# Attention probabilities turned in 32x32 blocks by VectorE and moved to their places through a scratch in DRAM, in place of transposes on TensorE

## What was changed

The four TensorE transposes of a tile and the bank they wrote to are gone. VectorE turns a normalised tile in 32x32 blocks (`turn_blocks`) into a buffer `blocked`, in which the blocks of one half pair (4 tiles, 128x2048 fp32, 1 MB) stand ordered by partition. When the four tiles are there, one DMA stores the half pair to a scratch in DRAM (`sv`), and after it has landed four DMAs of 256 KB each read it back to the four groups of 32 partitions (`mv`), with the blocks in their places of the full transpose. `probs_hi` on ScalarE reads the tile from SBUF instead of PSUM, and `probs_lo` moves from VectorE to GpSimd and works in place. Of four normalisations GpSimd keeps three and ScalarE takes one (`anorm`). `weigh` reads its 256 columns as four pieces of 64. The scores have three banks instead of two, the first layer's solo bank becomes two, the copy `n_wide` is dropped (ScalarE reads the bank), and `turned`, `alpha` and `qk_pair` lose their second buffer. The plans of all engines and of the DMA queue are written anew. Left out of the diff below: most of the plans, the semaphores, and the same renamings in layer 0.

```diff
--- before.py
+++ after.py
...
-    "weigh scores turn turn",
-    "weigh k1 N scores",
-    "turn turn O0 O1",
...
+    "A3 scores k1",
+    "N weigh weigh",
+    "scores C0 scores",
...
-    "norm pair",
-    "norm norm",
...
+    "norm norm pair",
+    "norm norm lo",
+    "lo lo lo",
...
+    "mv",
+    "sv",
+    "mv",
...
-        alpha = sb("alpha", [P, 2, N])
+        alpha = sb("alpha", [P, N])
...
-        qk_pair = sb("qk_pair", [P, 2, 4, N], F32R)
+        qk_pair = sb("qk_pair", [P, 4, N], F32R)
         v_st = sb("v_st", [P, T, HEADS, 2 * DH], F32R)
         prob = sb("prob", [P, SLOTS, N])
-        probT = sb("probT", [P, HALVES, 2, T, 2 * P], F32R)
+        scratch = nc.dram_tensor("scratch", [4, P, 4 * N], F32, kind="Internal").ap()
+        blocked = sb("blocked", [P, 2, 4, T, 4, BLK])
+        turned_lo_prob = sb("turned_lo_prob", [P, 2, 4, T, P], F32R)
+        turned_hi_prob = sb("turned_hi_prob", [P, 4, T, P], F32R)
...
-        S_bank = [bank(f"S_bank{i}") for i in range(2)]
-        T_bank = [bank(f"T_bank{i}") for i in range(2)]
+        S_bank = [bank(f"S_bank{i}") for i in range(3)]
         O_bank = bank("O_bank")
         R_bank = [bank(f"R_bank{i}") for i in range(2)]
-        L_bank = bank("L_bank")
+        L_bank = [bank(f"L_bank{i}") for i in range(2)]
...
+        def moved(R, ph, d):
+
+            return p_moved[ph % 2][d], 16 * ((8 * R.k + ph) // 2 + 1)
+
+        def stored(R, ph):
+
+            return p_stored[ph % 2], 16 * ((8 * R.k + ph) // 2 + 1)
+
+        def prob_tile(s):
+
+            return prob[:, s % SLOTS, :]
...
+            def store_probs(R, ph):
+                if due(R.n(8, ph - 3)):
+                    for d in range(4):
+                        sp.wait_ge(*moved(R, ph - 4, d))
+                sp.wait_ge(p_turned, R.n(32, 4 * ph + 4))
+                sp.dma_start(scratch[ph % 4, :, :],
+                             blocked[:, ph % 2, :, :, :, :].rearrange("p d c j i -> p (d c j i)")).then_inc(p_stored[ph % 2], 16)
+
+            def load_probs(R, ph):
+                sp.wait_ge(*stored(R, ph))
+                by_key_block = scratch[ph % 4, :, :].rearrange("(a j) (d x) -> d j a x", a=4, d=4)
+                for d in range(4):
+                    sp.dma_start(turned_lo_prob[BLK * d:BLK * (d + 1), ph % 2, :, :, :].rearrange("p a c x -> p a (c x)").bitcast(F32),
+                                 by_key_block[d]).then_inc(moved(R, ph, d)[0], 16)
...
-            def turn_probs(R, s):
-                pe.wait_ge(p_norm, R.n(32, s + 1))
-                if due(R.n(16, s // 2)):
-                    pe.wait_ge(t_lo[s % 2], R.n(16, s // 2))
-                for c in range(T):
-                    last = pe.transpose(T_bank[s % 2][:, c * P:(c + 1) * P], prob[:, s % SLOTS, c * P:(c + 1) * P],
-                                        ident[:, :])
-                last.then_inc(t_mm, 1)
...
             def weigh(R, g):
-                pair, half, w = half_of(g)
-
-                pe.wait_ge(t_lo[w], R.n(16, 4 * pair + 2 * half + 2))
+                ph, w = g // 2, g % 2
+
+                pe.wait_ge(p_lo, R.n(32, 4 * ph + 4))
                 if g == 0:
                     pe.wait_ge(ring_done, R.ring("k1", -1))
                 if g == 8:
@@ -626,17 +663,17 @@
                     pe.wait_ge(o_sum, R.n(16, g))
                 todo = [(c, s) for c in range(T) for s in (HI, LO)]
                 for c, s in todo:
-                    last = pe.matmul(O_bank[:, o_cols(w)], v_st[:, c, (2 * pair + w) % HEADS, :],
-                                     probT[:, half_buffer(R, g), s, c, :], start=(c, s) == todo[0], stop=(c, s) == todo[-1])
+                    probs = (turned_hi_prob[:, :, c, DH * w:DH * (w + 1)],
+                             turned_lo_prob[:, ph % 2, :, c, DH * w:DH * (w + 1)])[s]
+                    last = pe.matmul(O_bank[:, o_cols(w)], v_st[:, c, (2 * (ph // 2) + w) % HEADS, :], probs,
+                                     start=(c, s) == todo[0], stop=(c, s) == todo[-1])
...
-            def probs_hi(R, s):
-                pair, t, w = tile_of(s)
-                g = 4 * pair + t // 2 * 2 + w
-                if t % 2 == 0 and due(R.n(16, g - HALVES + 1)):
-                    act.wait_ge(pv_mm, R.n(16, g - HALVES + 1))
-                act.wait_ge(t_mm, R.n(32, s + 1))
-                split_hi(probT[:, half_buffer(R, g), HI, :, (t % 2) * P:(t % 2 + 1) * P],
-                         T_bank[s % 2][:, :].rearrange("p (c q) -> p c q", c=T), t_hi)
+            def probs_hi(R, m):
+                ph, a = m // 4, m % 4
+                if a == 0 and due(R.n(16, 2 * ph)):
+                    act.wait_ge(pv_mm, R.n(16, 2 * ph))
+                if a == 0:
+                    for d in range(4):
+                        act.wait_ge(*moved(R, ph, d))
+                split_hi(turned_hi_prob[:, a, :, :], turned_lo_prob[:, ph % 2, a, :, :].bitcast(F32), p_hi)
+
+            def normalise_last(R, ph):
+                slot = (4 * ph + 3) % SLOTS
+                act.wait_ge(p_inv, R.n(32, 4 * ph + 4))
+                act.activation(prob[:, slot, :], prob[:, slot, :], ACT.Copy,
+                               scale=rsum[:, slot:slot + 1]).then_inc(p_norm_act, 1)
...
             def reduce_scores(R, s):
-
                 if due(R.n(32, s - SLOTS + 1)):
-                    dve.wait_ge(t_mm, R.n(32, s - SLOTS + 1))
+                    dve.wait_ge(p_turned, R.n(32, s - SLOTS + 1))
                 dve.wait_ge(s_mm, R.n(32, s + 1))
-                if not (R.prologue and s == 32):
-                    invert_sums(R, s - 1)
                 slot = s % SLOTS
-                dve.tensor_tensor_reduce(prob[:, slot, :], S_bank[s % 2][:, :], mask[:, s % 8 // 2, :], -SCALE, HUGE,
-                                         ALU.add, ALU.min, negmax[:, slot:slot + 1]).then_inc(s_red, 1)
+                dve.tensor_tensor_reduce(prob_tile(s), score_bank(R, s)[:, :], mask[:, s % 8 // 2, :], -SCALE,
+                                         HUGE, ALU.add, ALU.min, negmax[:, slot:slot + 1]).then_inc(s_red, 1)
 
             def invert_sums(R, s):
                 dve.wait_ge(p_exp, R.n(32, s + 1))
                 slot = s % SLOTS
                 dve.reciprocal(rsum[:, slot:slot + 1], psum_row[:, slot:slot + 1]).then_inc(p_inv, 1)
 
-            def probs_lo(R, s):
-                pair, t, w = tile_of(s)
-                buf = half_buffer(R, 4 * pair + t // 2 * 2 + w)
-                dve.wait_ge(t_hi, R.n(32, s + 1))
-                cols = slice((t % 2) * P, (t % 2 + 1) * P)
-                split_lo(probT[:, buf, LO, :, cols], T_bank[s % 2][:, :].rearrange("p (c q) -> p c q", c=T),
-                         probT[:, buf, HI, :, cols], t_lo[w])
+            def turn_blocks(R, s):
+                ph = s // 4
+                if s % 4 == 0 and due(R.n(8, ph - 1)):
+                    dve.wait_ge(*stored(R, ph - 2))
+                if s % 4 == 3:
+                    if due(R.n(16, 2 * ph - 2)):
+                        dve.wait_ge(pv_mm, R.n(16, 2 * ph - 2))
+                    dve.wait_ge(p_norm_act, R.n(8, ph + 1))
+                else:
+                    dve.wait_ge(p_norm_pool, R.n(24, 3 * ph + s % 4 + 1))
+                dve.transpose(blocked[:, ph % 2, :, :, 2 * (s % 2) + s % 4 // 2, :].rearrange("p d c i -> p c d i"),
+                              prob_tile(s).rearrange("p (c d i) -> p c d i", c=T, i=BLK)).then_inc(p_turned, 1)
...
-            def normalise(R, s):
+            def normalise(R, q):
+                s = q // 3 * 4 + q % 3
                 pool.wait_ge(p_inv, R.n(32, s + 1))
-                slot = s % SLOTS
-                pool.tensor_tensor(prob[:, slot, :], prob[:, slot, :], rsum[:, slot:slot + 1].to_broadcast([P, N]),
-                                   ALU.mult).then_inc(p_norm, 1)
+                pool.tensor_tensor(prob_tile(s), prob_tile(s),
+                                   rsum[:, s % SLOTS:s % SLOTS + 1].to_broadcast([P, N]),
+                                   ALU.mult).then_inc(p_norm_pool, 1)
+
+            def probs_lo(R, m):
+                ph, a = m // 4, m % 4
+                pool.wait_ge(p_hi, R.n(32, m + 1))
+                pool.tensor_tensor(turned_lo_prob[:, ph % 2, a, :, :], turned_lo_prob[:, ph % 2, a, :, :].bitcast(F32),
+                                   turned_hi_prob[:, a, :, :].bitcast(F32), ALU.subtract).then_inc(p_lo, 1)
```

More of the change, by code:

```diff
@@ L29 @@
 P = 128
+BLK = 32
 HEADS = 8
@@ L80 @@
+    "N weigh weigh",
+    "scores C0 scores",
+    "O0 O1 scores",
+    "O2 O3 weigh",
+    "weigh scores C1",
+    "q2 k2 weigh",
+    "D0 scores weigh",
+    "D1 scores C2",
+    "W0 W1 scores",
+    "W2 W3 D2",
+    "C3 weigh weigh",
+    "scores D3 q3",
+    "k3 weigh weigh",
+    "scores E0 E1",
+    "scores scores E2",
+    "V0 E3 V1",
+    "scores B0 weigh",
+    "weigh q4 k4",
+    "B1 scores weigh",
+    "weigh scores V2",
+    "V3 scores B2",
+    "q1 weigh weigh",
+    "B3",
 )
 SCALAR_PLAN = (
-    "hi hi exp lows",
@@ L83 @@
```

(139 more changed lines are left out.)

190 lines of the change are left out of this document (79 added, 111 removed).

## What the kernel has to compute

```python
# layer 0: x = layernorm(x + gnn(x)), one head, F1 = 256
h = x @ W
e = leaky_relu(h @ a[0] + (h @ a[1]).T, 0.2) + NEG * (1 - adj)
gnn = concatenate([softmax(e) @ h, h], -1)
# layer 1: x = layernorm(x + attention(x)), per head
q, k, v = split_heads(x @ Wq.T + bq), split_heads(x @ Wk.T + bk), split_heads(x @ Wv.T + bv)
scores = where(adj == 0, -inf, q @ k.T / sqrt(64))
out = softmax(scores) @ v
x = layernorm(x + merge_heads(out) @ Wo.T + bo)
```

## Baseline

| what | value |
|---|---|
| median of 3 runs | 3468.46 us (3467.27 to 3468.61) |
| the profiled execution, its own time | 3468.5 us |
| its span in the profile | 3466.6 us |
| TensorE busy | 3412.3 us (98%) |
| VectorE busy | 2688.1 us (78%) |
| ScalarE busy | 2510.2 us (72%) |
| GpSimd busy | 1616.8 us (47%) |
| granted TensorE clock, mean | 0.995 of full speed |
| TensorE, weighing (`O_bank<-probT,v_st`) | 4096 matmuls, 586.6 us busy |
| HBM traffic | 73.41 MB read, 33.55 MB written, 31 GB/s |

### Its profile

How to read it: one execution, slowest core, us unless ns; L and a number is a source line. 1 busy time by engine, 2 the same in 40 slices (tenths; PEclk the granted TensorE clock), 3 DMA queues, 4 the chain that set the end, 5 groups by cost and what they waited for, 6 DMA issues and landing times.

```text
span 3466.6 us, 65791 instructions
## 1 busy us (share of the span) xinstructions
PE 3412.3 (98%) x23168; PEld 2903.8 (84%) x23168; DVE 2688.1 (78%) x7607; ACT 2510.2 (72%) x5382; POOL 1616.8 (47%) x1542
## 2 busy tenths in 40 slices
PE   6999999999999999999999999999999999999998
PEld 5888888888888888888888888888888888888886
DVE  5787777877777877778777778777787777877776
ACT  4776777776777767777777777677777777777775
POOL 2544454445454444544454544445444454444443
PEclk8999999999999999999999999999999999999999
DMA  3000011000111010110001110001100011100100
GB/s 128 19 22 28 25 38 38 31 26 22 34 38 38 20 31 25 37 38 31 26 21 36 38 35 22 26 31 38 38 25 32 19 38 37 32 25 25 31 13 25
DMA packets 59652, 111.19 MB, mean 32 GB/s; under 512 B 6720, under 2 KB 7488, under 8 KB 59328
## 3 DMA queue, kind: packets, MB, share of 16 engines
q1 hardware_dynamic: 59328, 106.99, 9.6%
HBM read 73.41 MB, written 33.55 MB: 31 GB/s over the span
## 4 chain that ended last, share of the span: by engine, by line
PE 97%; DVE 1%; ACT 1%; issue 0%; DMA 0%; POOL 0%; SPq 0%; ACTq 0%; DVEq 0%; POOLq 0%
PE R_bank L541 47%; PE O_bank L629 14%; PE T_bank L613 14%; PE S_bank L603 13%; PE L_bank L541 5%; PE L_bank L532 3%; PE L_bank L556 0%; DMA prob<-WkT 0%; POOL turned L985 0%; DVE prob L900 0%; PE O_bank L541 0%; DMA alpha<-a 0%; ACT tokens L674 0%; DVE n_wide L946 0%; ACT prob L734 0%
## 5 line engine op out<-in xcount | busy, mean ns | idle before, releaser
L965 POOL TENSOR_TENSOR prob<-prob,rsum 128x512 f32<-128x512 f32 x1024 | 1059.5, 1041 | 1309.3 <-DVE rsum L906 1307.4
L734 ACT ACTIVATE prob<-prob,negmax 128x512 f32<-128x512 f32 x1024 | 739.6, 722 | 323.3 <-DVE negmax L900 314.9
L659 ACT ACTIVATE probT<-T_bank 128x512 fp32r<-128x512 f32 x1024 | 579.0, 594 | 220.8 <-PE T_bank L613 214.6
L900 DVE CUSTOM_DVE_ANT_0 prob<-S_bank,mask 128x512 f32<-128x512 f32 x1024 | 695.5, 679 | 2.2 <-PE S_bank L603 1.1
L794 DVE TENSOR_TENSOR probT<-T_bank,probT 128x512 fp32r<-128x512 f32 x1024 | 675.9, 683 | 5.1 <-ACT probT L659 3.1
L613 PE MATMUL T_bank<-ident,prob 128*128 128x128 f32 x4096 | 597.7, 276 | 3.1 <-DVE probT L794 3.1
L629 PE MATMUL O_bank<-probT,v_st 128*128 128x256 f32 x4096 | 586.6, 288 | 2.8 <-DVE probT L794 2.8
L906 DVE RECIPROCAL rsum<-psum_row 128x1 f32<-128x1 f32 x1024 | 164.9, 161 | 542.7 <-PE S_bank L603 303.4
L613 PEld LDWEIGHTS T_bank<-ident,prob 128*128 128x128 f32 x4096 | 459.0, 141 | 106.1 <-issue 93.8
L629 PEld LDWEIGHTS O_bank<-probT,v_st 128*128 128x128 f32 x4096 | 522.2, 190 | 21.5 <-issue 11.5
L603 PE MATMUL S_bank<-qk_pair 64*128 64x512 f32 x3072 | 494.1, 426 | 2.5 <-DVE negmax L900 2.2
(11 more groups left out here) (84 smaller groups left out, 4374.0 us busy)
## 6 DMA issues: line engine op xcount, KB each, us to landing
tokens<-xT SPq DMA_DIRECT2D x128, 256.0 KB, 3.0
tokens<-x SPq DMA_DIRECT2D x128, 256.0 KB, 2.7
out<-tokens SPq DMA_DIRECT2D x128, 256.0 KB, 2.1
tokens<-adj SPq DMA_DIRECT2D x1, 1024.0 KB, 6.5
tokens<-WqT SPq DMA_DIRECT2D x1, 1024.0 KB, 5.5
prob<-WkT SPq DMA_DIRECT2D x1, 1024.0 KB, 7.9
tokens<-WvT SPq DMA_DIRECT2D x1, 1024.0 KB, 6.5
prob<-WoT SPq DMA_DIRECT2D x1, 1024.0 KB, 5.0
```

The lines of the kernel that those rows point to most:

```text
L659: act.activation(dst, src, ACT.Copy).then_inc(done, 1)
L734: act.activation(prob[:, slot, :], prob[:, slot, :], ACT.Exp, bias=negmax[:, slot:slot + 1], scale=-1.0, accum_out=psum_row[:, slot:slot + ...
L900: dve.tensor_tensor_reduce(prob[:, slot, :], S_bank[s % 2][:, :], mask[:, s % 8 // 2, :], -SCALE, HUGE, ALU.add, ALU.min, negmax[:, slot:s ...
L965: pool.tensor_tensor(prob[:, slot, :], prob[:, slot, :], rsum[:, slot:slot + 1].to_broadcast([P, N]), ALU.mult).then_inc(p_norm, 1)
```

## On the chip

The edit saved 6.7% of the run time.

The changed kernel takes 3235.35 us (median; 3227.29 to 3243.05) against 3468.53 us: a ratio of 0.9328, 95% interval 0.9300 to 0.9356, or 233 us less. The profiled execution took 3243.05 us, with a span of 3241.3 us.

A forecast was written before the change was run, and what follows sets the result against it. TensorE's work without transposes, 88 us a graph, and a DRAM buffer loop of 84 to 100 us were taken to bound it; 32 rounds of 96 us (3072) plus 30 us for the ends gave 3100 us, range 2920 to 3340 us.

The forecast's parts named there:

- the transposes' worth: TensorE: taking the transposes off it removes their whole row, 597.7 us of 3412.3 us, leaving about 2815 us, 88 us a graph.
- the floor near 2870 us: Whole kernel: TensorE's remaining work of about 2815 us plus the kernel's start and end allows no time below about 2870 us.
- The price of the new way: Whole kernel: waits among four engines at 84 to 88 us a graph and the DRAM path raise 2870 us to 3100 us.
- The forecast round of 96 us: Each of 32 rounds: about 96 us, against 88 us of TensorE work a graph; 32 x 96 = 3072 us.
- The ends: Start and end of the kernel, beside the 32 rounds: 30 us added to 3072 us.
- The loop over DRAM: Reuse of a turned-probabilities buffer, from last turn through store, load, splits and weighing: 21 to 25 us per two half pairs.
- The other engines: Work beside TensorE: VectorE near 2670 us, ScalarE 2730 us, GpSimd about 2700 us, DMA some 65% of the new span.

## Looking back

### Why the prediction was right in its range and wrong in its largest term

Forecast were 3100 us with 2920 to 3340 us, faster with a chance of 0.87; measured were 3235 us against 3468 us. The direction and the range held, the gain was 233 us instead of 368 us. That the number came within 135 us was in part luck: two large terms were off in opposite ways.

**The main cause.** The change is faster because it takes 4096 transposes off an engine that had no idle time in the rounds, and those are worth 345 us, not the 598 us of their row. That is measured: the old kernel with its transposes left out, and nothing put in their place, took 3123.35 us against 3468.1 us. Of these 345 us the changed kernel keeps 233 us. The other 112 us are the price of turning the probabilities on VectorE, carrying them through DRAM and splitting them on GpSimd.

**The step that failed: the transposes' worth.** The prediction subtracted the whole 597.7 us that the transposes' row showed from TensorE's busy time, and put the floor near 2870 us. TensorE's busy time fell by 390 us, and with the transposes left out and nothing in their place the kernel took 3123 us. The row counts, with each group of four transposes, the tail of the last one, during which TensorE already runs the next group: in the timeline four read 0.60 us, and the next group starts after 0.35 us (0.43 us on average). With three of four transposes left out the time fell by 285 us, 93 ns each, and not by 146 ns each, with TensorE still 98% busy. It could have been seen beforehand: in a stretch of 2592 us of the kernel before, the TensorE groups of all lines add up to 2910 us. The Trainium skill, page Perfetto Trace Analysis, section Identifying the Most-Contended Engine, warns that TensorE's busy share is not a good measure of how close a kernel is to its limit, because pipelined instructions look smaller in the trace. This case agrees that it misleads, but here the error has the other sign: the row put 146 ns on an operation whose absence gave back 93 ns, and the measurement decides.

**The price of the new way was put too high.** From its floor of 2870 us to 3100 us the prediction charged 230 us; measured are 112 us, some 85 us of it in the rounds and 35 us in the ends (by profiled spans, which lie 120 us apart). The forecast round of 96 us had 88 us of TensorE's work and 8 us of waits; measured are 97.7 us with 93.7 us of work and 4.0 us of waits. It came close because the two errors had opposite signs, not because the steps were right.

**The ends.** The prediction put 30 us beside the 32 rounds and gave no source for it. As the span less 32 rounds they took 72 us in the kernel before and 115 us in the changed one. Of the 141 us between the forecast and the profiled span of 3241.3 us, 85 us are the ends and some 55 us the rounds.

**The loop over DRAM.** The prediction let the round be set by a loop: turn, store, load, high split, low splits, weigh, then the same buffer again two half pairs later, 21 to 25 us (its terms as written add up to 19.6 to 24.6 us). Its length was right: over half pairs 16 to 239 of the trace it is 23.4 us on average. One half pair of the changed kernel in the chain of waits (start, duration, what):

```profile
1639.78 0.68 DVE blocked L958
...
1640.54 5.12 DMA scratch<-blocked
...
1647.29 5.69 DMA turned_lo_prob<-scratch
...
1653.09 0.64 ACT turned_hi_prob L696
...
1653.80 5.04 POOL turned_lo_prob L1018 x4
...
1658.88 3.31 PE O_bank L668 x16
```

From the start of the last turn to the end of the weighing this is 22.4 us, against 24.4 us for two half pairs. The parts differ a little from the forecast: issuing the four loads takes 1.6 us before the last of them is on its way, which the prediction left out, and the weighing took 3.31 us and not 2.3 us. So the loop just fits. The one wait that closes it, the last turn of a half pair on the weighing two half pairs back, left VectorE idle for 5.4 us in five places in the whole kernel. There is hardly any slack, though: 97 of 254 last turns start within 0.1 us of the end of that weighing. That the loop doesn't set the round by itself rests on the run in which the loads read a second DRAM tensor, filled at the start, and so no longer waited for the store's landing: the way through DRAM was 1.3 us shorter and the round 1.2 us, where four loops a round would have given some 5 us, and the whole time fell by only 11 us (37 us in the rounds by the profiled executions, less a costlier start).

There is a second, shorter loop, which the prediction left out: the high parts have one buffer, so a half pair's first high split waits for the weighing of the half pair before. ScalarE stood idle for it for 76 us, 31 times. What a second buffer would give was not tried.

**What the price is made of.** TensorE's idle time in three kernels, by stretch:

| idle, us | start (200 us) | middle | end | sum |
|---|---|---|---|---|
| before | 37 | 0 | 17 | 54 |
| before, no transposes | 42 | 44 | 26 | 112 |
| changed | 53 | 115 | 51 | 219 |

The changed kernel idles 107 us longer on TensorE than the old one without transposes, which makes up most of the 120 us between these two profiled spans; the other 13 us are busy time (3021.8 against 3009.1 us). Much of it is the wait of the weighing for GpSimd's low split, the last step before it. TensorE's own waits in the changed kernel, in total (us, times, longest):

```profile
PE O_bank L668 <- POOL turned_lo_prob L1018: 96.7, 39, 8.6
PE S_bank L649 <- DVE negmax L940: 38.2, 49, 2.0
PE L_bank L586 <- POOL turned L1038: 20.8, 4, 14.2
PE L_bank L577 <- ACT alpha L741: 18.5, 13, 3.3
```

37 of the 96.7 us fall outside the stretch from 200 to 3000 us: at the start and the end there is no other graph's work to put between a half pair's scores and its weighing, and each takes the whole way through DRAM. That is argued from the waits; no run changed the ends alone. Four runs of the changed kernel size the parts: low splits cut to a quarter gave 51 us, no wait for the store's landing 11 us, both 77 us, and 141 us less VectorE work 6 us. With the first two together, the round is 95.2 us, as in the old kernel without transposes (95.1 us). These runs shorten work or remove a wait; how far another order of the same work would go was not tried.

**The other engines.** Their work was sized well: VectorE 2808 us (forecast 2670), ScalarE 2632 (2730), GpSimd 2726 (2700), DMA 68% of the span (65%). Most of VectorE's surplus is the mask step described below (193.5 us, 87.9 us before). They stand at 81 to 87%, and none is full.

**The clock.** The mean granted clock fell from 0.995 to 0.977 of full speed. The prediction left this out. Windows of the changed kernel around one wait, clock in the third column from the right:

```profile
1656.00:1659.00 3.00, 0.85 (x7) 0.51 (x6) 2.93 (x8) 2.98 (x6) 3.00 (x4) 1.00 0.29 63
1659.00:1660.00 1.00, 1.00 (x7) 1.00 (x8) 0.96 (x3) 0.95 (x4) 1.00 (x1) 0.73 1.09 291
1660.00:1662.00 2.00, 2.00 (x11) 1.89 (x9) 1.87 (x5) 0.81 (x2) 2.00 (x3) 0.50 1.06 224
1662.00:1664.00 2.00, 2.00 (x11) 1.18 (x10) 0.44 (x1) 1.66 (x3) 1.02 (x2) 0.78 0.34 68
```

TensorE had stood idle for 2.15 of 3 us, waiting for the low split; then the clock stood at 0.50, the 1.2 GHz level, while it weighed. The 16 matmuls of this weighing took 3.31 us, 1.95 us at full clock elsewhere in the chain. As a bound, the shortfall times the span is 0.023 x 3241 = 74 us, against 0.005 x 3467 = 17 us before and 0.007 x 3121 = 22 us in the old kernel without transposes (0.993); some of it falls in stretches in which TensorE waits anyway. No run holds the clock up, so its share in the 112 us stays open, between nothing and some 50 us.

### What to carry to other kernels

Before a group's busy time on TensorE is booked as a gain, look in the timeline at how long after the group's start the next one begins, or leave the work out in one run; short groups between long ones read much longer than they are worth. A run of the old kernel with the costly work left out and nothing in its place gives the largest gain that can be had in that order of work, and splits any result into what was removed and what the replacement costs. Where four engines run at 80 to 95% in fixed orders, a member's share of the chain that ended last doesn't say what shortening it gives: here DMA went from 16% to 3% of the chain and GpSimd from 12% to 31%, and the time fell by 11 us. Start and end of the kernel want a term of their own, read from the kernel before: here they were 72 us, not 30.

### What the runs showed of the hardware that was not expected

VectorE and GpSimd slow each other down where certain steps overlap. The first layer's mask step on VectorE, whose two inputs both lie in SBUF, took 686 ns in the kernel before and 1511 ns on average in the changed one, though its code does the same; with GpSimd's low splits cut to a quarter it took 860 ns. The changed kernel's row first, then the one of that run:

```profile
L892 DVE CUSTOM_DVE_ANT_0 alpha<-alpha,mask 128x512 f32<-128x512 f32 x128 | 193.5, 1511 | 5.5
```
```profile
L892 DVE CUSTOM_DVE_ANT_0 alpha<-alpha,mask 128x512 f32<-128x512 f32 x128 | 110.1, 860 | 5.5
```

It isn't new with the change, only moved. In the kernel before, the leaky step ahead of the mask step, which also reads two inputs from SBUF, took 987 ns on average and up to 1530 ns (median 690 ns), and all of the 62 instances that took over 900 ns overlap a GpSimd operation, none of the other 66 does; the mask step there never met one. In the changed kernel the 119 of 128 mask steps that took over 900 ns overlap one, and the other 9 don't. The leaky step before and after:

```profile
L846 DVE SCALAR_TENSOR_TENSOR alpha<-alpha 128x512 f32<-128x512 f32 x128 | 126.3, 987 | 0.8 <-ACT alpha L700 0.8
```
```profile
L888 DVE SCALAR_TENSOR_TENSOR alpha<-alpha 128x512 f32<-128x512 f32 x128 | 113.1, 884 | 4.2 <-ACT alpha L737 4.2
```

One of these mask steps in the timeline of the changed kernel, with the leaky step before it and what GpSimd did meanwhile:

```profile
1599.80 3.47 POOL L1018 TENSOR_TENSOR turned_lo_prob<-turned_lo_prob,turned_hi_prob 128x512 fp32r<-128x512 f32 x2
...
1599.73 0.68 DVE L888 SCALAR_TENSOR_TENSOR alpha<-alpha 128x512 f32<-128x512 f32 x1
1600.46 1.66 DVE L892 CUSTOM_DVE_ANT_0 alpha<-alpha,mask 128x512 f32<-128x512 f32 x1
```

Both lose: VectorE's step takes 1.66 instead of 0.69 us, and GpSimd's two splits 3.47 us where two medians are 2.60 us. The leaky step, which started 0.07 us before the first split, kept its 0.68 us. The score reduction, the same kind of operation with one input in PSUM, stayed at 681 ns. The Trainium skill, page SBUF — State Buffer, section Who interferes with whom, says that a VectorE instruction with two SBUF inputs contends with a GpSimd instruction that reads SBUF, and one with at most one SBUF input, outside the two-port modes, does not; the rows of the mask step and of the score reduction agree. It costs VectorE about 106 us on the mask step, of which the leaky step gives 13 us back; 141 us less VectorE work elsewhere moved the time by 6 us.

The store of 1 MB lands in 4.2 us and the four loads of 256 KB in 5.4 us each, side by side. Sent together, without the wait between them, they took 5.1 and 6.8 us: of the 4.2 us that the removed wait should have gained, 1.3 us were left at the last landing.
